# Odd target one-hots on ScalarE, and TensorE loops in the first mixture, in a four-layer graph network

### Which function is being tuned?

```python
# first attention layer: 20000 edges (src, dst), 8 heads of 96
fs = (x @ Ws + bs).reshape(-1, H, D)
fd = (x @ Wd + bd).reshape(-1, H, D)
e = jax.nn.leaky_relu(fs[src] + fd[dst], 0.2)
logits = jnp.einsum('ehd,hd->eh', e, attn)
m = jax.ops.segment_max(logits, dst, num_segments=N)
ex = jnp.exp(logits - m[dst])
denom = jax.ops.segment_sum(ex, dst, num_segments=N)
out = jax.ops.segment_sum((ex / denom[dst])[:, :, None] * fs[src], dst, num_segments=N)
...
# first mixture: top 2 of 8 experts, each 768 -> 3072 -> 768
for e in range(E):
    h = jax.nn.gelu(x @ w1[e] + b1[e], approximate=False)
    out = out + combine[..., e:e + 1] * (h @ w2[e] + b2[e])
```

### What was edited?

Two parts. In the first edge layer VectorE's one operation for an odd tile's target one-hot (`is_equal` with the target number) is left out; ScalarE makes it in two, the absolute difference of the column number and the target number into a scratch tile, and then relu(1 - difference). Three of them are made ahead, the others six tiles ahead, at the end of ScalarE's round for a tile. In the first mixture TensorE's program, which was written out for every unit and group, becomes a loop over the units with, in each variant, a loop over pairs of groups for the first ten groups. Since a loop body can't tell the first group from the others, the four output banks are cleared by one matmul each ahead of the unit, behind a wait for the end of the last unit's output (`s_uy`) that stood at the first `second` before, and all matmuls of `second` add up.

```diff
+        odd_gap = [O[:, 4, GW + 64 * k:GW + 64 * (k + 1)].bitcast(F16) for k in range(2)]
...
                     if i % 2:
-                        pe.wait_ge(s_odd, i // 2 + 1)
+                        pe.wait_ge(s_odd, 2 * (i // 2) + 2)
...
-                for g in range(NG - 1):
-                        first(u, g + 1, columns)
-                        if g == NG - 2:
-                            turn(u + 1, 0)
-                            turn(u + 1, 1)
-                        second(u, g, columns)
+                    with pe.Fori(0, NG // 2 - 1) as p:
+                        done = u * NG + p * 2
+                        for k in range(2):
+                            first(done, k + 1, columns)
+                            second(done, k, columns)
+                    done = u * NG + (NG - 2)
+                    first(done, 1, columns)
+                    turn(u + 1, 0)
+                    turn(u + 1, 1)
+                    second(done, 0, columns)
                     turn(u + 1, 2)
-                    second(u, NG - 1, columns)
+                    second(done, 1, columns, closes=True)
...
+                def clear():
+
+                    for bank in range(2, 6):
+                        pe.matmul(PS[:, bank, 0:384], ones[0:1, 0:P // 2].bitcast(BF16),
+                                  ident[0:1, 1:2].bitcast(BF16)[:, 0:1].to_broadcast([1, 384]), start=True, stop=False,
+                                  skip_group_check=True)
...
-                    first(u + 1, 0)
+                    first(u * NG + NG, 0, fresh=u * (KD // 2) + KD)
+                    pe.wait_ge(s_uy, u + 1)
+                    clear()
...
-                first(0, 0)
-                unit(0)
-
-                def units_from(u):
+                first(0, 0, fresh=KD // 2)
+                clear()
+                with pe.Fori(0, NU) as u:
                     with pe.If(units > u):
                         unit(u)
-                        if u + 1 < NU:
-                            units_from(u + 1)
-
-                units_from(1)
...
+                def odd_targets(i):
+                    act.activation(odd_gap[i // 2 % 2], iota16, ACT.Abs, bias=idf[:, 1, i:i + 1], scale=-1.0)\
+                       .then_inc(s_odd, 1)
+                    wait(act, s_ohu, i - 7)
+                    act.wait_ge(s_odd, 2 * (i // 2) + 1)
+                    act.activation(oht[i % 8], odd_gap[i // 2 % 2], ACT.Relu, bias=ones[:, 0:1], scale=-1.0)\
+                       .then_inc(s_odd, 1)
+
+                if g == 0:
+                    act.wait_ge(s_sorted, 1)
+                    for i in range(1, 6, 2):
+                        odd_targets(i)
...
                         if i + 2 < ES:
                             turned_onehot(i + 2)
+                        if i % 2 and i + 6 < ES:
+                            odd_targets(i + 6)
...
-                def odd_targets(i):
-                    wait(dve, s_ohu, i - 7)
-                    dve.tensor_scalar(oht[i % 8], iota16, idf[:, 1, i:i + 1], None, ALU.is_equal).then_inc(s_odd, 1)
-
-                for i in range(1, 6, 2):
-                    odd_targets(i)
                 for i in range(ES):
                     weigh_end(i)
                     if i:
                         head_sums(i - 1)
                     weigh_start(i)
-                    if i % 2 and i + 6 < ES:
-                        odd_targets(i + 6)
```

More of the change, by code:

```diff
@@ L1026, in turn @@
                         pe.wait_ge(s_ux, u * 16 + 16)
-                    if b == 2:
-                        wait(pe, s_ha, u * (NG * FC) - 1)
+                    if b == 2 and not isinstance(u, int):
+                        pe.wait_ge(s_ha, u * (NG * FC) - 1)
                     for k in range(2):
@@ L1037, in both, with first @@
                     return PS[:, bank, :].rearrange("p (j n) -> p j n", j=2)[:, :, 0:columns]
[L1039 to L1043, removed]
+                def first(done, k, columns=TU, fresh=None):
+                    pe.wait_ge(s_lo1, done + (k + 1))
+                    if fresh is not None:
+                        pe.wait_ge(s_ul, fresh)
@@ L1044, in first @@
                     for c in range(FC):
[L1045 to L1052, removed]
+                        for kk in range(KD):
+                            if kk == 0:
+                                wait(pe, s_ha, done * FC + (k * FC + c - 1))
+                            w = (kk * FC + c) * P
+                            pe.matmul(both(c, columns), w1s[:, k % 2, 0, w:w + P],
+                                      urowsT2[:, :, kk * TU:kk * TU + columns], start=kk == 0, stop=False)
+                            mm = pe.matmul(PS[:, c, 0:columns], w1s[:, k % 2, 1, w:w + P],
+                                           urowsT2[:, 0, kk * TU:kk * TU + columns], start=False, stop=kk == KD - 1)
@@ L1053, in first, with second @@
                         mm.then_inc(s_ua, 1)
[L1055 to L1059, removed]
+                def second(done, k, columns, closes=False):
+                    pe.wait_ge(s_lo2, done + (k + 1))
                     for c in range(FC):
[L1061 to L1065, removed]
+                        pe.wait_ge(s_hl, done * FC + (k * FC + c + 1))
+                        ends = closes and c == FC - 1
+                        large = [hid2[:, k % 2, c, 0:P], hid2[:, k % 2, c, 192:192 + P]]
+                        small = [hid2[:, k % 2, c, 320 + P * s:320 + P * (s + 1)] for s in range(2)]
+                        pair = hid2[:, k % 2, c, P:2 * P]
@@ L1066, in second @@
                         for half in range(2):
                             w = c * D + half * 384
-                            w_large, w_small = w2s[:, g % 2, 0, w:w + 384], w2s[:, g % 2, 1, w:w + 384]
+                            w_large, w_small = w2s[:, k % 2, 0, w:w + 384], w2s[:, k % 2, 1, w:w + 384]
                             out = PS[:, 2 + half, 0:384]
-                            pe.matmul(out, large[0], w_large, start=opens, stop=False)
-                            pe.matmul(out, large[0], w_small, start=False, stop=False)
@@ L1072, in second @@
-                            mm = pe.matmul(out, small[0], w_large, start=False, stop=closes)
+                            pe.matmul(out, large[0], w_large, start=False, stop=False, skip_group_check=True)
+                            pe.matmul(out, large[0], w_small, start=False, stop=False, skip_group_check=True)
+                            mm = pe.matmul(out, small[0], w_large, start=False, stop=ends, skip_group_check=True)
                             out = PS[:, 4 + half, 0:384]
                             if columns > 3 * P // 2:
-                                pe.matmul(out, large[1], w_large, start=opens, stop=False)
-                                pe.matmul(out, large[1], w_small, start=False, stop=False)
-                                mm = pe.matmul(out, small[1], w_large, start=False, stop=closes)
+                                pe.matmul(out, large[1], w_large, start=False, stop=False, skip_group_check=True)
+                                pe.matmul(out, large[1], w_small, start=False, stop=False, skip_group_check=True)
+                                mm = pe.matmul(out, small[1], w_large, start=False, stop=ends, skip_group_check=True)
@@ L1078, in second @@
                             elif columns > P:
-                                pe.matmul(out, pair, w_large, start=opens, stop=False)
-                                mm = pe.matmul(out, pair, w_small, start=False, stop=closes)
+                                pe.matmul(out, pair, w_large, start=False, stop=False, skip_group_check=True)
+                                mm = pe.matmul(out, pair, w_small, start=False, stop=ends, skip_group_check=True)
                     mm.then_inc(s_ub, 1)
-                def groups(u, columns):
-                    for g in range(NG - 1):
-                        first(u, g + 1, columns)
-                        if g == NG - 2:
-                            turn(u + 1, 0)
-                            turn(u + 1, 1)
-                        second(u, g, columns)
+                def clear():
[3 more added lines that the diff above has]
+                                  skip_group_check=True)
```

### Where does the old version spend its time?

How to read it: one execution, slowest core, us unless ns; L and a number is a source line. 1 busy time by engine, 2 the same in 40 slices (tenths; PEclk the granted TensorE clock), 3 DMA queues, 4 the chain that set the end, 5 groups by cost and what they waited for, 6 DMA issues and landing times.

```text
span 3141.3 us, 42158 instructions
## 1 busy us (share of the span) xinstructions
PE 2654.7 (85%) x13285; PEld 2161.0 (69%) x13285; DVE 2125.4 (68%) x4317; ACT 1305.6 (42%) x2600; POOL 725.1 (23%) x902
## 2 busy tenths in 40 slices
PE   5979999697999756789998999588968888987998
PEld 2536666484799734779898999547635545676998
DVE  7978888885676565898777777657673346764322
ACT  0036666571477521666555566317221103352110
POOL 4858888600266511000000000200010000000000
PEclk8989999898999875999999999788988799976999
DMA  9700110160142304776665466510001000002210
GB/s 314 234 29 30 30 37 30 47 183 30 35 49 49 31 16 143 259 249 215 205 208 203 170 237 221 187 41 1 29 36 54 23 17 29 17 1 91 82 69 24
DMA packets 72665, 310.33 MB, mean 99 GB/s; under 512 B 22857, under 2 KB 23294, under 8 KB 67259
## 3 DMA queue, kind: packets, MB, share of 16 engines
q1 hardware_dynamic: 51616, 272.78, 27.8%
q0 software_dynamic: 20816, 34.51, 3.5%
HBM read 260.52 MB, written 46.70 MB: 98 GB/s over the span
## 4 chain that ended last, share of the span: by engine, by line
PE 66%; DVE 17%; POOL 5%; issue 5%; DMA 3%; ACT 3%; SPq 1%; POOLq 0%; DVEq 0%; ACTq 0%
PE PS L815 15%; PE PS L905 10%; PE PS L1152 8%; PE PS L952 7%; PE PS L1049 6%; PE PS L1051 3%; POOL logits L708 2%; PE PS L938 2%; DVE w1s L2131 2%; PE PS L1070 2%; PE PS L1072 2%; PE PS L1071 2%; PE PS L1133 1%; DVE w2s L2136 1%; POOL F L696 1%
## 5 line engine op out<-in xcount | busy, mean ns | idle before, releaser
L815 PE MATMUL PS<-large_rows,turned 125*128 x1448 | 527.6, 367 | 39.1 <-issue 18.4
L815 PE MATMUL PS<-small_rows,turned 125*128 x1448 | 492.1, 343 | 0.0
L708 POOL DMA_INDIRECT logits<-lgr,key x362 | 362.5, 1001 | 245.8 <-DVE lgr L1772 175.8
L1049 PE MATMUL PS<-urowsT,w1s 128*128 128x384 f32 (+2 forms) x1164 | 366.4, 378 | 57.3 <-issue 33.1
L905 PE MATMUL PS<-WB,XT 128*125 128x384 f32 (+1 forms) x1120 | 387.7, 506 | 0.0
L815 PEld LDWEIGHTS PS<-large_rows,turned 125*128 125x128 f32 x1448 | 272.6, 188 | 87.4 <-issue 75.2
L905 PEld LDWEIGHTS PS<-WB,XT 128*125 128x125 f32 x1120 | 212.2, 192 | 159.8 <-issue 34.7
L952 PE MATMUL PS<-F,PT 125*125 125x96 f32 (+3 forms) x1500 | 294.0, 349 | 19.2 <-ACT PT L1358 8.2
L1051 PE MATMUL PS<-urowsT,w1s 128*128 128x192 f32 (+2 forms) x1164 | 303.4, 261 | 7.2 <-issue 7.2
L1049 PEld LDWEIGHTS PS<-urowsT,w1s 128*128 128x128 f32 x1164 | 229.4, 197 | 89.6 <-issue 63.4
L815 PEld LDWEIGHTS PS<-small_rows,turned 125*128 125x128 f32 x1448 | 272.3, 188 | 8.1
(11 more groups left out here) (345 smaller groups left out, 4944.0 us busy)
## 6 DMA issues: line engine op xcount, KB each, us to landing
XN<-in_L_ffn_w SPq DMA_DIRECT2D x98, 769.0 KB, 4.3
PB<-in_L_ffn_w SPq DMA_DIRECT2D x97, 768.0 KB, 5.5
WB<-node_ids SPq DMA_DIRECT2D x44, 512.0 KB
logits<-NEG SPq DMA_DIRECT2D x8, 1367.2 KB
WB<-logits SPq DMA_DIRECT2D x5, 2187.5 KB
slot_rows<-NEG POOLq DMA_DIRECT2D x13, 768.0 KB, 57.4
slot_outs<-NEG POOLq DMA_DIRECT2D x12, 768.0 KB, 93.6
C<-in_L_ffn_expert_w SPq DMA_DIRECT2D x8, 1152.0 KB, 5.3
```

The costliest lines, as they stand in the source:

```text
L708: pool.indirect_dma_start(out=table, out_offset=bass.IndirectOffsetOnAxis(ap=key[:, i:i + 1], axis=0), in_=lgr[:, i % EU, 0:HEADS[g]["h"]] ...
L815: mm = pe.matmul(out, ohT[i % 3][:, (1 - side) * P:(2 - side) * P], part[side][:, bass.ds(c, 1), a:b].rearrange("p o n -> p (o n)"), start ...
L1049: pe.matmul(both(q % 2, columns), w1s[:, g % 2, 0, w:w + P], urowsT2[:, :, k * TU:k * TU + columns], start=k == 0, stop=False)
```

### How long did it take before?

| | |
|---|---|
| median of 3 runs | 3144.93 us |
| the profiled execution: time | 3143.14 us |
| the profiled execution: span | 3141.3 us |
| mean granted clock of TensorE | 0.909 |
| TensorE matmul busy | 2654.7 us (85%) |
| TensorE weight load busy | 2161.0 us (69%) |
| VectorE busy | 2125.4 us (68%) |
| ScalarE busy | 1305.6 us (42%) |
| GpSimd busy | 725.1 us (23%) |
| in 60 us of the first edge layer (300 to 360 us): TensorE / VectorE / ScalarE / GpSimd busy | 54.11 / 53.81 / 37.23 / 51.90 us |
| in 60 us of the first mixture (1620 to 1680 us): TensorE / VectorE / ScalarE busy | 60.00 / 51.05 / 39.74 us |
| the chain that ended last, shares of the span | TensorE 66%, VectorE 17%, GpSimd 5%, issue 5% |

### Did it help?

Run time went down by 1.2%.

The changed kernel takes 3107.39 us (median of 4 runs, 3101.68 to 3108.67) against 3144.06 us for the kernel before beside it: 0.988 times, 95% interval 0.9863 to 0.9897. Timed again later, it took 3101.48 us against 3142.17 us, 0.9868 times (0.985 to 0.9886). It is 37 to 41 us faster; 10 us slower had been forecast.

A forecast was written before the change was run, and what follows sets the result against it. The prediction took a three-engine ring to bound the first edge layer and TensorE the first mixture's full units. It summed 3144.9 + 4 (one-hots) + 8 (jumps), less 2 (tiles VectorE held up), to 3155 us, range 3136 to 3180.

The forecast's parts named there:

- What bounds the mixture, and where: First mixture: TensorE binds the full units, and its sequencer needs 3.01 us between two units, some seven times.
- What the gap consists of: First mixture, between units: 3.01 us of TensorE's sequencer for the value load and the branches, all kept by the loop.
- The price of new jumps: First mixture: some 40 inner jumps back free; outer jump and inner exit 0.5 us each, eight times, 8 us.
- the outer jump and the inner exit: First mixture: the unit loop's jump back and the group loop's exit, 0.5 us each, eight times, 8 us slower.
- The clears inside the gap: First mixture: four clearing matmuls per unit, expected to run inside the 3.01 us gap between units.
- The one-hots: First edge layer: ScalarE's two operations, 0.8 to 0.85 us in 0.75 idle, late on 90 odd tiles; 4 us net.
- the ring: First edge layer: TensorE, ScalarE and VectorE pass a tile round in turn, about 2.24 us a tile.
- The 2 us for tiles held up by VectorE: A gain of 2 us taken off the sum, for tiles that VectorE held up.
- The bound that I put on the gain: First edge layer: taking the odd one-hot off VectorE gives at most 0.03 us a tile, under 5 us over 181 tiles.
- The other side: Cheaper branches close most of seven 3 us mixture gaps and ScalarE's operations fit: about 3125 us; faster by over 0.2%: 0.22.

### Why was the prediction wrong?

**What bounds the mixture, and where: right.** TensorE binds the units of 192 and 256 rows, and stops between units for "issue". The gap that I read was 3.01 us on the chain of waits, and I took seven of them; in the weight loads the same stop is 4.28 us, part of which the chain gives to the wait ahead of it.

**What the gap consists of: the step that failed.** I wrote that between two units the sequencer needs 3.01 us "for the value load and the branches", and that the loop keeps all of them; so I gave the loops no gain and 8 us of cost. The number of branches was kept and even grew (from 28 to 84 in the mixture), but their price wasn't. The value load takes 0.31 us and a branch that falls through 0.065 to 0.09 us. What made the gap were taken jumps whose target wasn't in TensorE's instruction memory: 13 of 3.3 to 6.8 us, 64.2 us in sum, on a sequencer that runs 2 to 3 us ahead of the array (a jump of 6.2 us showed as a stop of 4.3 us, one of 3.8 us as a stop of 1.0 us). With the code in loops the targets are still there from the unit before: 2 jumps are dear, the others take 0.17 to 0.25 us, and 7 transfers of instructions in place of 55 serve the mixture. That is the main cause of the result. Runs bear it out from three sides. With all branches removed and the code written out the kernel took 3086.26 us against 3142.49. With both loops kept and code for 6 of the 12 groups in each variant (4 in the changed kernel) it took 3103.79 us and had 2 dear jumps; with code for 8 groups it had 14 and took 3164.95 us. And with the group loop written out, a hint that lets the target of the unit loop's jump back be fetched ahead, and nothing else changed, took the kernel from 3164.14 to 3140.55 us.

**Where the 40 us of the mixture went.** The mixture took 766.2 us before and 726.2 us after. By the outputs of the units, the last six take 590.4 us before and 554.2 us after, 36.2 us less. Stops of TensorE (starts of matmuls more than 0.45 us apart) from the third unit on add up to 36.5 us before and 8.8 us after, 27.7 us less. I put the 8.5 us that are left down to the clock, which stood at 1.2 GHz for 34 us in those units before and for none after; half of 34 would be 17 us at most, and the clears took some back. The division between the two is worked out, not measured by a run, and it differs between traces: in a second one of the changed kernel the clock stood low for 7 us and the six units took 557.4 us.

**The price of new jumps: half right.** That the jumps back of the group loop are free held: 0.21 us each, hidden (40 branches, of which 32 jump back and 8 leave the loop). I read it off a later loop whose body is some 360 matmuls, or about 46 KB, and which jumps back twice in 0.22 to 0.24 us. For the outer jump and the inner exit I had put in 8 us; they cost 0.2 us and under 0.1 us on the sequencer. But the outer jump back costs up to 7.3 us when the groups in the body are written out, and that kernel is slower than the one before (3164.14 against 3141.57 us). My evidence said that jumps back are cheap, and I didn't ask why forward jumps beside them were not.

**The clears inside the gap: wrong, and small.** The gap in which they were to hide is gone, and with both loops written out, so that the clears, the earlier wait, the accumulating and the moved one-hots are left, the kernel took about 10 us more than the kernel before (3151.52 against 3141.33 us).

**The one-hots: right mechanism, no effect.** One operation over 128 columns takes 0.39 to 0.40 us, as estimated, and the pair takes 0.88 us from its first start to its last end. It starts 0.1 us before the end of the operation ahead of it, so it ends where the tail copy starts, and the ring isn't held up. I had put 4 us on it; with only the one-hots moved the kernel took 1.0007 times the kernel before (0.9997 to 1.0016), and the edge layer 416.6 us in both. The 2 us for tiles held up by VectorE weren't seen either. (The bound that I put on the gain, 0.03 us on 181 tiles, is 5.4 us and not under 5; nothing hangs on it.)

**The other side.** The way out that I named, cheaper branches in a shorter program, was the true one, at 3125 us for most of seven gaps of 3 us. I gave it as the other side, without a look at what one branch takes. It came to 3107 us since there was more than the gap on the chain: 4 to 6.5 us of idle per boundary, a second jump on the way out of a variant, and the clock behind it.

### What carries over to other kernels?

Before you price a gap called "issue", ask the trace for the branches of that engine by line: here a branch that fell through or found its code took 0.07 to 0.25 us, nearly every one that didn't 3.3 to 7.9 us, and its duration told them apart. If dear ones are there, make the code that is run by turns small enough to be kept, and cut both loops at once: here the unit loop alone made the kernel 22 us slower, the group loop alone changed nothing, and both together gained 37 to 41 us. Code without taken jumps ran through 34 blocks of 16 KB here without being held up. And when a block is put in to test a distance, look for its branch in the trace first: one whose condition can't be true may be left out of the program.
